# Turning QKV's tokens on VectorE with moves inside SBUF, and dividing attention's output block by block

## The diff under test

In QKV, for chunks 1 to 7, x is loaded so that each band of 32 partitions holds 128 consecutive tokens, VectorE transposes 32 by 32 blocks in step 4, and 24 DMAs within SBUF move the blocks into the place of `xn` (`turned`); ScalarE's modulation reads them there. TensorE's transposes stay for chunk 0 alone. The steps of the five tiles lie at other places of the chunk: 9, 10, 11 and 12 instead of 5 to 9 (7 to 11 in chunk 0). In attention, each block of 512 queries is divided as it comes: its sums go to DRAM, come back as 32 by 16, are inverted on VectorE, go to DRAM, come back spread over 36 partitions, and GpSimd multiplies; a hop lies 2 to 4 half-blocks behind the one before. The last three blocks are divided in the projection's first two chunks. The selection matrix, the `turn` matmuls and the multiplies of VectorE behind them go; ScalarE and GpSimd split the loaded tokens directly.

```diff
     def step(c, k):
         if c:
-            return range(k, k + 1)
-        return range(2) if k == 3 else range(k - 2, k - 1) if k in (4, 5) or 7 <= k < 12 else range(0)
+            return {9: range(5, 6), 10: range(6, 8), 11: range(8, 9), 12: range(9, 10)}.get(k, range(k, min(k + 1, 5)))
+        return {3: range(2), 4: range(2, 3), 5: range(3, 4), 6: range(4, 5), 10: range(5, 7), 11: range(7, 9),
+                12: range(9, 10)}.get(k, range(0))
...
     def sync(e):
         def load(c):
...
+            for i in range(4):
+                rows = slice(c * CH + i * 128, c * CH + i * 128 + 128)
+                e.dma_start(xin[c % 2][i * 32:i * 32 + 32, :, :], xf[rows, :].rearrange("(t p) c -> p t c", p=32)).then_inc(
+                    s_x[c % 2], 16)
+
+        def move(c):
+            e.wait_ge(s_tp, KT + c)
+            blocks = xin[c % 2][:, :, :].rearrange("p t c -> p (t c)").rearrange("p (j r) -> p j r", r=128)
+            for i in range(4):
+                src, tok = blocks[i * 32:i * 32 + 32], slice(i * 128, i * 128 + 128)
+                for j in range(4):
+                    p, n = slice(j * 32, j * 32 + 32), 5 if j < 2 else 4
+                    e.dma_start(turned[p, 0:n, tok], src[:, j:4 * n - 3 + j:4, :]).then_inc(s_xl, 16)
+                    if j > 1:
+                        e.dma_start(turned[p, 4, tok], src[:, 14 + j, :]).then_inc(s_xl, 16)
...
                 if kind == "qk":
+                    if c + 1 < NCH and n == (1 if c else 3):
+                        move(c + 1)
...
     def tensor(e):
...
-                if c + 1 < NCH:
-                    for p in step(c, k):
-                        prepare(c + 1, p)
...
     def vector(e):
...
+            elif n == 4 and c:
+                e.wait_ge(s_xn, c + 1)
+                blocks = xin[i][:, :, :].rearrange("p t c -> p (t c)").rearrange("p (j t c) -> p j t c", t=4, c=32)
+                for t in range(4):
+                    ins = e.transpose(blocks[:, :, t, :], xn[:, t, 0:C].rearrange("p (j c) -> p j c", c=32))
+                ins.then_inc(s_tp, 1)
...
     def scalar(e):
...
-                e.wait_ge(s_tp, k + 1)
+                if c:
+                    e.wait_ge(s_xl, 16 * MOVES * c)
+                else:
+                    e.wait_ge(s_tp, k + 1)
...
-                e.activation(hf[j][:, :], pt[j][:, :], ACT.Identity, bias=adaT[:, 0, kt, b:b + 1],
+                e.activation(hf[j][:, :], turned[:, kt, :] if c else pt[j][:, :], ACT.Identity, bias=adaT[:, 0, kt, b:b + 1],
                              scale=adaT[:, 1, kt, b:b + 1]).then_inc(s_hf, 1)
...
 class Prefetch:
+    def sums_out(self, e, n, sm):
+        hd, cols = self.rows(n)
+        e.wait_ge(self.s_oc, n + 1)
+        e.dma_start(sm[hd:hd + 1, cols], self.oc[n % 4][D:D + 1, :]).then_inc(self.s_sm, 16)
+
+    def sums_in(self, e, n, sm):
+        hd, cols = self.rows(n)
+        e.wait_ge(self.s_sm, 16 * (n + 1))
+        e.dma_start(self.sr[n % 2][:, :], sm[hd, cols].rearrange("(p f) -> p f", f=16)).then_inc(self.s_sr, 16)
+
+    def invert(self, e, n):
+        e.wait_ge(self.s_sr, 16 * (n + 1))
+        if n:
+            e.wait_ge(self.s_rm, 16 * n)
+        e.reciprocal(self.rc[:, :], self.sr[n % 2][:, :]).then_inc(self.s_rc, 1)
+
+    def inverse_out(self, e, n, rm):
...
+    def inverse_in(self, e, n, rm):
+        hd, cols = self.rows(n)
+        e.wait_ge(self.s_rm, 16 * (n + 1))
+        e.dma_start(self.rb[n % 2][:, :], rm[hd, cols].partition_broadcast(D)).then_inc(self.s_rb, 16)
+
+    def divide(self, e, n):
+        oc = self.oc[n % 4]
+        e.wait_ge(self.s_oc, n + 1)
+        e.wait_ge(self.s_rb, 16 * (n + 1))
+        e.tensor_tensor(oc[0:D, :], oc[0:D, :], self.rb[n % 2][:, :], ALU.mult).then_inc(self.s_od, 1)
...
 def phase_attention
-        s.turn = s.b - LAST - 1 if s.b is not None and LAST < s.b <= LAST + KT else None
-        s.turned = None if s.turn is None else use("turn", s.turn)
+        s.ready = s.b - LAST - 1 if s.b is not None and LAST < s.b <= LAST + KT else None
...
+        s.sums = (hb - 7) // 4 if hb > 6 and hb % 4 == 3 else None
+        s.summed = (hb - 11) // 4 if hb > 10 and hb % 4 == 3 else None
+        s.inverse = (hb - 12) // 4 if hb > 11 and hb % 4 == 0 else None
+        s.inverted = (hb - 14) // 4 if hb > 13 and hb % 4 == 2 else None
+        s.divide = (hb - 16) // 4 if hb > 15 and hb % 4 == 0 else None
+        s.over = (hb - 17) // 4 if hb > 16 and hb % 4 == 1 else None
...
-            if s.turn is not None:
-                turn(s.turn, s.turned)
...
 def phase_proj
     def tensor(e):
...
-            if kind == "turn":
-                if n == 0:
-                    e.wait_ge(W.s_rr, 32 * (HCH if c < HCH else 2 * HCH - (c < NCH - 1)))
-                turned_free(e, kind, k)
-                e.matmul(pt[place[kind, k] % 4][:, :], sel[:, n, :], W.rr[:, c % HCH, :], start=True, stop=True).then_inc(
-                    s_ta, 1)
```

More of the change, by code:

```diff
@@ L148, in __init__ @@
         self.stg, self.gt, self.w = stg, gt, w
[L149 to L153, removed]
+        self.rb = [S.sb(f"rb{i}", [D, CH]) for i in range(2)]
+        self.sr = [S.sb(f"sr{i}", [32, 16]) for i in range(2)]
+        self.rc = S.sb("rc", [32, 16])
+        S.sb("gap", [128, 4224 - 2 * CH - 3 * 16 - 2 * CH])
         self.gb = S.sb("gb", [128, 2, C])
@@ L157, in __init__ @@
         self.ah, self.al = ah, al
-        self.oc = [S.sb(f"oc{i}", [VW, 512]) for i in range(2)]
+        self.oc = [S.sb(f"oc{i}", [VW, 512]) for i in range(4)]
         self.s_o = S.sems("o", 2)
-        self.s_who, self.s_sel, self.s_bc, self.s_gb = S.sem("who"), S.sem("sel"), S.sem("bc"), S.sem("gb")
+        self.s_bc, self.s_gb = S.sem("bc"), S.sem("gb")
         self.s_a, self.s_x, self.s_xg = S.sems("a", 2), S.sems("x", 2), S.sem("xg")
-        self.s_ta, self.s_u, self.s_ah, self.s_al = S.sem("ta"), S.sem("u"), S.sem("ah"), S.sem("al")
@@ L163, in __init__ @@
[L163 to L183, removed]
+        self.s_ah, self.s_al = S.sem("ah"), S.sem("al")
+        self.s_oc, self.s_sm, self.s_sr = S.sem("oc"), S.sem("sm"), S.sem("sr")
+        self.s_rc, self.s_rm, self.s_rb, self.s_od = S.sem("rc"), S.sem("rm"), S.sem("rb"), S.sem("od")
@@ new lines, in rows @@
+    def rows(self, n):
+        h, u = divmod(n, 4)
+        return h % H, slice(h // H * L + u * 512, h // H * L + u * 512 + 512)
+    def sums_out(self, e, n, sm):
[6 more added lines that the diff above has]
+        e.dma_start(self.sr[n % 2][:, :], sm[hd, cols].rearrange("(p f) -> p f", f=16)).then_inc(self.s_sr, 16)
@@ new lines, in invert @@
+    def invert(self, e, n):
[5 more added lines that the diff above has]
+        hd, cols = self.rows(n)
+        e.wait_ge(self.s_rc, n + 1)
+        e.dma_start(rm[hd, cols].rearrange("(p f) -> p f", f=16), self.rc[:, :]).then_inc(self.s_rm, 16)
+    def inverse_in(self, e, n, rm):
+        hd, cols = self.rows(n)
+        e.wait_ge(self.s_rm, 16 * (n + 1))
+        e.dma_start(self.rb[n % 2][:, :], rm[hd, cols].partition_broadcast(D)).then_inc(self.s_rb, 16)
@@ L185, in load_tokens, with store @@
+    def divide(self, e, n):
[3 more added lines that the diff above has]
+        e.tensor_tensor(oc[0:D, :], oc[0:D, :], self.rb[n % 2][:, :], ALU.mult).then_inc(self.s_od, 1)
+    def store(self, e, n, ot):
+        hd, cols = self.rows(n)
+        e.wait_ge(self.s_od, n + 1)
+        e.dma_start(ot[hd * D:hd * D + D, cols], self.oc[n % 4][0:D, :]).then_inc(self.s_o[n % 2], 16)
     def load_tokens(self, e, c, oi, ot):
@@ L194, in load_x @@
         e.dma_start(x1[:, :, :], xf[rows, :].rearrange("(t p) c -> p t c", p=128)).then_inc(self.s_x[c % 2], 16)
[L196 to L200, removed]
 class LastTile:
@@ L347, in program @@
     sm = dram("sm", [H, T])
+    rm = dram("rm", [H, T])
     hth = dram("hth", [KT, 128, 2 * CH])
@@ L399, in program @@
                     with ExitStack() as ctx:
-                        phase_proj(nc, Scope(nc, ctx, "c", top), W, rest, first, N, ident, ks0, adaT, eps, gd, xf, ot, sm,
+                        phase_proj(nc, Scope(nc, ctx, "c", top), W, rest, first, N, ident, ks0, adaT, eps, xf, ot, sm, rm,
                                    W_fc1, b_fc1, hth, htl, hw, y1)
@@ L463, in phase_qkv @@
     s_qo, s_vo = A.sems("qo", 2), A.sems("vo", 2)
+    s_xl = A.sem("xl")
+    MOVES = 24
     vx0, vx1 = [q[:, :, :, :].rearrange("p h t d -> p (h t d)") for q in vx]
@@ L472, in phase_qkv @@
     sq = wa0[2:5] + [xf0[:, 0:2 * C], xf0[:, 2 * C:4 * C]]
+    turned = xf0.rearrange("p (k r) -> p k r", r=CH)
     V, QK = slice(2 * C, 3 * C), slice(0, 2 * C)
@@ L532, in load @@
         def load(c):
[L533 to L536, removed]
+            if c == 0:
+                e.dma_start(xin[0][:, :, :], xf[0:CH, :].rearrange("(t p) c -> p t c", p=128)).then_inc(s_x[0], 16)
+                return
+            if c == 2:
+                e.wait_ge(s_xn, 1)
+            elif c > 2:
+                e.wait_ge(s_xl, 16 * MOVES * (c - 2))
```

(160 more changed lines are left out.)

52 lines of the change are left out of this document (11 added, 41 removed).

## What the kernel has to compute

```python
ada = silu(c) @ W_ada + b_ada
shift_msa, scale_msa, gate_msa, shift_mlp, scale_mlp, gate_mlp = split(ada, 6)
h = modulate(layernorm(x), shift_msa, scale_msa)      # x * (1 + scale) + shift
qkv = h @ W_qkv + b_qkv                               # 576 -> 3 * 576
o = softmax(q * 36 ** -0.5 @ k.T) @ v                 # per head
x = x + gate_msa * (o @ W_proj + b_proj)
h = modulate(layernorm(x), shift_mlp, scale_mlp)
x = x + gate_mlp * (gelu(h @ W_fc1 + b_fc1) @ W_fc2 + b_fc2)
```

## The kernel as it stood

| What | Value |
|---|---|
| Time of the profiled execution | 3255.73 us |
| Its span | 3254.0 us |
| TensorE (PE) matmul busy | 3238.2 us, 100% of the span, 19049 matmuls |
| VectorE (DVE) busy | 2161.4 us, 66% |
| ScalarE (ACT) busy | 1695.6 us, 52% |
| GpSimd (POOL) busy | 358.3 us, 11% |
| Stretch 100 to 200 us (QKV): PE busy, matmuls | 100.00 us, 575 |
| Stretch 600 to 2250 us (attention, start of the projection): PE, DVE busy | 1645.67 us, 1401.53 us |
| The projection's spreading matmuls (L1671) | 35, start to end 396 ns in the median |

### Profiler output for the unedited kernel

The page is one execution under the profiler, slowest core; times in us unless marked ns, Lnnn a source line. Parts: engine busy times, 40 slices in busy tenths (PEclk is TensorE's granted clock), DMA queues, the critical chain, the costliest instruction groups (busy, mean ns, idle before and its releaser), DMA issues. The chain is left out here.

```text
span 3254.0 us, 52481 instructions
## 1 busy us (share of the span) xinstructions
PE 3238.2 (100%) x19049; PEld 2117.3 (65%) x19049; DVE 2161.4 (66%) x4134; ACT 1695.6 (52%) x3183; POOL 358.3 (11%) x284
## 2 busy tenths in 40 slices
PE   9999999999999999999999999999999999999999
PEld 7888744444444444444444444449998898989988
DVE  6444488888888888888888888857633433433332
ACT  4323377777777777777777777765611112211110
POOL 0000010111100000010000000026411010000000
PEclk9999999999999999999999999999999999999999
DMA  7554442333323232323232333328722122421211
GB/s 241 179 165 149 153 93 59 75 74 76 66 59 66 59 65 56 68 63 69 59 69 59 65 63 65 63 63 276 238 95 77 53 82 71 142 69 57 80 46 55
DMA packets 187841, 299.53 MB, mean 92 GB/s; under 512 B 66783, under 2 KB 87791, under 8 KB 180670
## 3 DMA queue, kind: packets, MB, share of 16 engines
q1 hardware_dynamic: 187582, 296.17, 34.1%
HBM read 193.99 MB, written 101.43 MB: 91 GB/s over the span
## 5 line engine op out<-in xcount | busy, mean ns | idle before, releaser
L1306 DVE TENSOR_REDUCE q_mx<-b_st 128x1 f32<-128x512 f32 x1512 | 988.6, 681 | 147.8 <-PE b_st L1240 142.8
L1380 ACT ACTIVATE b_pt<-b_st 128x512 f32<-128x512 f32 x2048 | 1055.1, 609 | 8.6 <-PE b_st L1256 8.5
L1268 PE MATMUL b_op<-b_pt,b_vs 128*37 128x512 f32 x4096 | 981.5, 600 | 2.1 <-DVE b_ob L1349 2.1
L1373 ACT ACTIVATE b_early<-b_st 128x512 f32<-128x512 f32 x504 | 302.3, 600 | 451.3 <-PE b_st L1240 451.3
L1268 PEld LDWEIGHTS b_op<-b_pt,b_vs 128*37 128x37 f32 x4096 | 203.5, 113 | 444.3 <-issue 360.2
L2125 PE MATMUL d_pm<-d_vh,d_ah 128*128 128x288 f32 x1152 | 339.3, 295 | 0.8 <-DVE d_al L2163 0.8
L2126 PE MATMUL d_pm<-d_vl,d_ah 128*128 128x288 f32 x1152 | 339.5, 295 | 0.0
L2127 PE MATMUL d_pm<-d_vh,d_al 128*128 128x288 f32 x1152 | 339.5, 295 | 0.0
L1306 DVE TENSOR_REDUCE q_mx<-b_early 128x1 f32<-128x512 f32 x504 | 339.4, 673 | 0.0
L1444 POOL TENSOR_TENSOR w_oc<-b_oa,b_ob 37x512 f32<-37x512 f32 x127 | 161.3, 1270 | 1440.4 <-DVE b_ob L1349 1437.4
L1240 PEld LDWEIGHTS b_st<-q_hh,b_qa 36*128 36x128 f32 x1024 | 128.7, 184 | 223.5 <-DVE q_mx L1306 197.7
(11 more groups left out here) (414 smaller groups left out, 4685.7 us busy)
## 6 DMA issues: line engine op xcount, KB each, us to landing
qkh<-a_th SPq DMA_DIRECT2D x72, 256.0 KB, 2.1
qkl<-a_tl SPq DMA_DIRECT2D x72, 256.0 KB, 2.3
d_yi<-y SPq DMA_DIRECT2D x64, 288.0 KB, 3.0
n_oi<-hw SPq DMA_DIRECT2D x12, 1024.0 KB, 5.8
vd<-a_vx SPq DMA_DIRECT2D x8, 1184.0 KB, 6.6
b_vs<-vd SPq DMA_DIRECT2D x32, 296.0 KB, 3.0
a_x<-in_x SPq DMA_DIRECT2D x8, 1152.0 KB, 6.8
q_qs<-qkh SPq DMA_DIRECT2D x32, 288.0 KB
```

The costliest lines, as they stand in the source:

```text
L1268: ins = e.matmul(op[64 * a:64 * a + VW, :], vs[h % 2][:, j + 8 * a, :], pt[g % NP][:, a * 512:a * 512 + 512], start=j == 0, stop=j == 7)
L1306: e.tensor_reduce(mx[:, k // 2, col:col + 1], src, AX.X, ALU.max).then_inc(s_mx, 1)
L1373: e.activation(early[:, :], bank(slot)[:, :], ACT.Copy).then_inc(s_cp, 1)
L1380: e.activation(pt[g % NP][:, a * 512:a * 512 + 512], bank(k)[:, :], ACT.Exp, scale=SCALE).then_inc(s_p, 1)
```

## Expected

TensorE was taken to bound every stage touched; savings of 20.8 and 9 us against 24 us of pauses gave about -6 us, or +18 us with the clock falling at every border; predicted 3270 us, range 3245 to 3292 us.

## Timing with the edit

Run time went up by 3.1%.

The changed kernel took 3360.25 us, the median of four runs (3359.46 to 3361.67), beside 3258.24 us of the kernel before on the same chip: a ratio of 1.0312, 95% interval [1.0299, 1.0325]. It lies above the range of the prediction.

The account below looks back on a forecast made before the run.

Parts of the forecast that it names:

- Only TensorE's matmuls and pauses count: Every stage touched: TensorE is busy for 100% of the span, so only matmuls removed or new TensorE pauses move the end.
- The transposes give 20.8 us: QKV: 140 of TensorE's 160 transposes go, at 23.8 us for 160, saving 20.8 us.
- A pause of 3.5 us at each of seven borders between chunks, 24 us: QKV: the next chunk's first product waits for evictions, modulation, rounded copy and remainder; 3.5 us, seven times 24 us.
- The clock falls behind the pauses, up to 24 us: QKV borders: TensorE's granted clock may fall after each pause, losing 3.4 us; 24 us if at every border, expected at most.
- The moves ahead of the stores: QKV: 24 moves per chunk stand ahead of the stores on the same queue and can lengthen a pause; no size given.
- The 40 matmuls that spread the inverted sums give 9 us: Division of attention: 40 spreading matmuls go, put at 0.2 to 0.25 us each, 9 us in all.
- The small hops of the division: Attention: they lie off the path, each hop having at least two half-blocks of time; no cost.
- the sum with the lower clock at every border: Whole kernel: all terms added, with TensorE's clock falling after every QKV border, give +18 us.

## Looking back

### Why the prediction gave the right direction and a ninth of the size

The forecast was 12 us more, and 102 us more were measured. The main cause is the time that SyncE takes to issue the moves. One of the 24 DMAs of a chunk keeps its queue for about 0.6 us, 15.8 to 16.6 us together in each of the seven chunks, and the stores of the Q and K tiles stand behind them. ScalarE, which needs the two store buffers back, waited 155 us for stores in QKV instead of 18 us; TensorE then ran out of PSUM banks, its output buffers, and the next chunk's tiles, which ScalarE makes in the same order of work, came late at the border between two chunks. With 6 of the 24 moves, the others left out, the kernel took 3281.2 us instead of 3360.3 us; with all 24 issued by GpSimd it took 3304.9 us; and the kernel before with nothing but 24 copies per chunk that nobody reads took 3295.6 us instead of 3257.9 us. That the moved bytes themselves hold the stores up is a smaller part: in the changed kernel the 72 stores of the low halves of Q and K stood in the queue for 216 us in all instead of 3, and took 229 us instead of 210 from issue to landing; with the moves issued by GpSimd it was 10 us in the queue and 276 us to landing.

Point by point:

- *Only TensorE's matmuls and pauses count: right.* TensorE was idle for 91.3 us more in QKV and lost 27.4 us to a slower pace, less 15.7 us of transposes; that is 103 us.
- *The transposes give 20.8 us: right in direction, too large.* In chunks without a pause at full clock, the same products took 49.03 us with 20 transposes among them and 46.80 us without. That is 2.2 us per chunk and 15.7 us in seven; the busy time, from which the prediction took its figure, counts what overlaps the products around them.
- *A pause of 3.5 us at each of seven borders between chunks, 24 us, because the next chunk's fifth tile is made behind the last product: right as a mechanism.* With 6 moves it was 3.2 us at three borders and 25.3 us in all. In the kernel before with only the tiles' places changed it was 2.8 us at the longest and 17.0 us in all, while transposes filled 0.6 us more; that kernel took 3286.9 us, 29 us more. In the changed kernel the borders cost 57.5 us, up to 14.1 us each, for the reason above.
- *The clock falls behind the pauses, up to 24 us: right in kind.* Behind 9.6 us of idleness the granted clock was 0.50, and 25 matmuls ran in the first full 4 us instead of 32. Everything that slowed TensorE's pace came to 15.3 us with 6 moves and to 27.4 us in the changed kernel, and only 8.7 us with the tiles' places alone, where the pauses were 2.8 us.
- *The moves ahead of the stores "can lengthen a pause": the step that failed.* It was named and given no price. The sum held no term for 24 issues of 0.6 us on one queue, and took the queue's order as a risk for one pause, though what it holds up is the stores, ScalarE and through it every later step of the chunk: ScalarE's waits for stores rose by 137 us, and six waits of 31.4 us together came up in the middle of chunks, where the prediction had no pause at all.
- *The 40 matmuls that spread the inverted sums give 9 us: wrong.* The two figures named for it, 100 us for 575 matmuls and half of 396 ns, give 0.17 to 0.20 us each, 7 to 8 us in all. And with QKV as before and the division changed, the kernel took 3259.7 us, a ratio of 1.0 [0.999, 1.001]. TensorE's waits for ScalarE in front of the second normalization's transposes rose from 1.7 to 7.0 us. The small hops of the division did lie off the path: attention took 1769.7 us before and 1769.6 us after.

The direction did not hang on the step that failed: with 6 of the 24 moves the kernel was 22 us slower than before, near the 18 us of the sum with the lower clock at every border. That these two are so close is partly luck, as the 9 us of the division did not come and the transposes gave 5 us less.

The two causes, issue time and late places, strengthen each other: alone, the added copies cost 38 us and the late places 29 us, less 15.7 us of transposes 51 us, and the change cost 102 us. The late stores push ScalarE behind by as much as the tiles then lack at the border, where the late places leave no room: 17.0 us of border waits with the late places alone, 57.5 us with both. That the remaining 51 us come from this alone is an inference from these waits; no run added both to the kernel before.

Under "Issuing engines are not separate DMA queues" the page "DMA: Bandwidth & Descriptors" of the Trainium skill says that starting DMAs from several engines saves only the time in which a sequencer initiates them, "which is usually small relative to the DMA itself". For one move the trace agrees, with 0.6 us of issue beside 2.1 us to landing. But 24 issues in a row held the stores behind them back for 16 us, and giving them to GpSimd was worth 55 us, with the same bytes to move.

What stays open: with 6 moves ScalarE still waited 75.4 us for stores, before 18.2. The changed kernel also loads x as four DMAs instead of one ahead of the same stores, which keeps the queue for 2.2 us in the chunk read instead of 0.5 us; that was not tried alone.

### What to carry to other kernels

Price a DMA twice: the transfer, and the time for which its issue keeps the queue, times their number, and see which transfers stand behind it and who needs their buffers back. A step that is put later in a pipelined loop is to be checked against the next iteration's first wait: without slack there, another delay of the same engine reaches the critical path, as the late stores did here.

### What the runs showed of the hardware that was not expected

- The issue of a 64 or 80 KB move with 512-byte pieces took 0.606 us of SyncE in the median, nearly twice the 0.320 us of a 256 KB store in 2 KB rows; a move of 16 KB took 0.598 us. GpSimd issued the same moves in 0.567 and 0.527 us; they landed after 3.8 and 4.0 us in the median, where SyncE's took 2.1 and 1.8 us.
- Pauses of TensorE of the same length did not always lower its clock. With only the tiles' places changed, six borders had a pause of 2.8 us each: in the 4 us behind it the granted clock was 1.00 at two of them, with 30 matmuls, and between 0.50, the lower level, with 16 matmuls, and 0.68 at the other four. With 6 moves, behind the six border pauses of 3.2 to 6.0 us, it was 0.50 to 0.60 each time.
- VectorE's 32 by 32 transposes took 0.74 us per 128 x 576, and no wait of TensorE in QKV names them.
- Twenty transposes among the products of a chunk cost TensorE 2.2 us, where their busy time is 3.0 us.
